# A recommendation tower on one core: eleven instead of twelve tables by one-hot products, a new order of steps, and y stored as rows

### Which function is being tuned?

```python
e = jnp.stack([tbl_0[ids[:, 0]], ..., tbl_26[ids[:, 26]]], axis=1)   # (512, 27, 128)
dot = jnp.einsum('bnd,bmd->bnm', e, e)
z = dot.reshape(512, 27 * 27)[:, idx]          # the 351 pairs i < j
h = jnp.concatenate([z, dense_ctx], axis=1)    # (512, 367)
h = jnp.maximum(h @ W_top1 + b_top1, 0.0)      # W_top1 (367, 512)
h = jnp.maximum(h @ W_top2 + b_top2, 0.0)      # W_top2 (512, 256)
y = h @ W_top3                                 # W_top3 (256, 1)
```

### What was edited?

One table of 1,000 rows moves from the one-hot products to the gathers: 22 half tables instead of 24, and 64 gathers instead of 60, in 16 groups of four rather than groups of 4, 4, 4 and 3 per chunk. In the order, the fourth group, which stood behind the fourth table, stands behind the fifth, nine instead of ten groups stand among the tables, the ninth behind the last of them, and the other seven stand between the later steps. The fourth chunk's fill stands ahead of the third chunk's first layer, so that its flips stand ahead of that layer's work on VectorE. TensorE turns the identity 28 times at its start, into a bank that is not read then. The four y columns are turned into four rows by TensorE, copied by VectorE and stored by one DMA of four rows of 128 numbers.

```diff
--- before.py
+++ after.py
@@ -25,15 +25,15 @@
 
 P = 128
 QUAD = 32
-WHOLE = 12
+WHOLE = 11
 
 
 
 
 
 ORDER = (
-    "wwgwwgwwgwwgwwgwwgwwgwwgwwgwwgwwww"
-    "ffffpggffffTp1gg2ffffTp1g2gffffT1p2T12"
+    "wwgwwgwwgwwwwgwwgwwgwwgwwgwwwwg"
+    "ffffpgffffTp1ggffff2Tp1gg2Tggffffp1T212"
 )
 STEPS = {"w": "whole", "g": "group", "f": "fill", "p": "pack", "T": "tiles", "1": "layer1", "2": "layer2"}
 
@@ -75,6 +75,7 @@
     PARTBUFS = 3
     AHEAD = PARTBUFS - 1
     FILLG = 8
+    WARM = 28
     FILLS = NQ // FILLG
 
     TROWS = tables[0].shape[0]
@@ -149,6 +150,7 @@
         h1_sb = sb("h1_sb", [P, T1, P])
         z_sb = sb("z_sb", [P, 2, H2])
         y_sb = sb("y_sb", [P, CHUNKS])
+        y_rows = sb("y_rows", [CHUNKS, P])
 
         turned_ps = [psum(f"turned_ps{i}", [P, TG, P]) for i in range(2)]
 
@@ -179,6 +181,8 @@
         def h2_ps(c):
 
             return mlp_bank(c, 0)[:, HALF:2 * HALF, :].rearrange("p a b -> p (a b)")
+
+        y_ps = mlp_ps[1][0:CHUNKS, 2, :]
 
         ids_in = sem("ids_in")
         ids_wide_in = [sem(f"ids_wide_in{k}") for k in range(WHOLE)]
@@ -213,6 +217,8 @@
         layer2 = sem("layer2")
         biased = sem("biased")
         y_made = sem("y_made")
+        y_turned = sem("y_turned")
+        y_copied = sem("y_copied")
         y_out = sem("y_out")
         LAYER_IN = 16 * (5 + KT)
 
@@ -272,10 +278,9 @@
                     for t, (lo, hi) in enumerate(DENSE):
                         sp.dma_start(packed_t[PAIRS:KSIZE[t], t, :], dense[lo:hi, :]).then_inc(layer_in, 16)
 
-            for c in range(CHUNKS):
-                sp.wait_ge(y_made, c + 1)
-                sp.dma_start(out[c * P:(c + 1) * P, :], y_sb[:, c:c + 1]).then_inc(y_out, 16)
-            sp.wait_ge(y_out, 16 * CHUNKS)
+            sp.wait_ge(y_copied, 1)
+            sp.dma_start(out.rearrange("(c p) o -> c (p o)", c=CHUNKS), y_rows[:]).then_inc(y_out, 16)
+            sp.wait_ge(y_out, 16)
 
         @block.gpsimd
         def _(pool):
@@ -391,11 +396,15 @@
                 last.then_inc(layer2, 1)
 
             pe.wait_ge(ident_ready, 1)
+            for n in range(WARM):
+                nc.tensor.transpose(mlp_ps[1][:, n % 4, :], ident[:], ident[:])
             steps = {"whole": whole, "group": group, "fill": fill, "tiles": tiles,
                      "layer1": layer1_, "layer2": layer2_}
             for step, x in plan:
                 if step in steps:
                     steps[step](x)
+            pe.wait_ge(y_made, CHUNKS)
+            nc.tensor.transpose(y_ps, y_sb[:], ident[:]).then_inc(y_turned, 1)
 
         def copy_ring(copy, c, q):
 
@@ -489,6 +498,8 @@
                     dve.wait_ge(layer_in, LAYER_IN)
                 if step in steps:
                     steps[step](x)
+            dve.wait_ge(y_turned, 1)
+            nc.vector.tensor_copy(y_rows[:], y_ps).then_inc(y_copied, 1)
 
         @block.scalar
         def _(act):
```

### What does the profiler show before the change?

The page is one execution under the profiler, slowest core; times in us unless marked ns, Lnnn a source line. Parts: engine busy times, 40 slices in busy tenths (PEclk is TensorE's granted clock), DMA queues, the critical chain, the costliest instruction groups (busy, mean ns, idle before and its releaser), DMA issues.

```text
span 124.2 us, 2224 instructions
## 1 busy us (share of the span) xinstructions
PE 93.6 (75%) x904; PEld 78.8 (63%) x904; DVE 80.2 (65%) x83; ACT 68.5 (55%) x93; POOL 63.2 (51%) x67
## 2 busy tenths in 40 slices
PE   0049999999949479969996959899797879379300
PEld 0035788888838267848884949788785879269100
DVE  3199999999999999999910085862582107911200
ACT  4199999999999956889533008190153112511000
POOL 3878878878878878778777777760000000000000
PEclk9999999999999976999999999999999999967985
DMA  2999997785776969941121222211000000000000
GB/s 49 268 371 386 338 206 218 267 225 170 257 210 184 253 173 364 324 117 42 46 58 49 54 59 54 57 42 27 0 0 5 0 0 5 0 0 0 0 0 0
DMA packets 7498, 15.16 MB, mean 122 GB/s; under 512 B 2288, under 2 KB 3056, under 8 KB 7488
## 3 DMA queue, kind: packets, MB, share of 16 engines
q1 hardware_dynamic: 5568, 11.08, 29.0%
q0 software_dynamic: 1920, 3.94, 11.3%
HBM read 15.01 MB, written 0.00 MB: 121 GB/s over the span
## 4 chain that ended last, share of the span: by engine, by line
PE 35%; POOL 28%; issue 10%; DVE 9%; DMA 7%; ACT 4%; DVEq 0%
POOL rows L296 28%; PE prod_ps L353 12%; PE prod_ps L323 6%; DMA rows<-in_tbl,ids_sb 6%; DVE table_sb L420 5%; PE turned_ps L378 4%; PE mlp_ps_dve L390 3%; PE turned_ps L323 3%; PE mlp_ps_dve L378 3%; PE mlp_ps_act L378 2%; DMA ids_sb<-in_ids 1%; PE turned_ps L390 1%; DVE h_sb L438 1%; PE turned_ps L365 1%; ACT packed L402 1%
## 5 line engine op out<-in xcount | busy, mean ns | idle before, releaser
L296 POOL DMA_INDIRECT rows<-in_tbl,ids_sb x60 | 62.5, 1041 | 19.2 <-issue 18.0
L468 DVE TENSOR_TENSOR onehot<-ids_wide,mlp_ps_dve 128x1536 fp32r<-128x1536 int32 x24 | 40.9, 1748 | 3.4 <-DMA ids_wide<-in_ids_whole 3.4
L323 PE MATMUL prod_ps<-onehot,table_hi 128*128 128x512 f32 x64 | 18.7, 416 | 0.0
L323 PE MATMUL prod_ps<-onehot,table_lo 128*128 128x512 f32 x64 | 18.0, 405 | 0.0
L528 ACT ACTIVATE distance<-ids_wide,minus_row_no 128x512 f32<-128x512 int32 x24 | 16.0, 719 | 3.6 <-DMA ids_wide<-in_ids_whole 3.5
L420 DVE STREAM_TRANSPOSE table_sb<-prod_ps 128x864 f32<-128x864 f32 x8 | 8.2, 1061 | 13.8 <-PE prod_ps L353 13.8
L353 PE MATMUL prod_ps<-rows_t 128*59 128x54 f32 x512 | 14.7, 218 | 3.1 <-DVE table_sb L420 1.4
L353 PEld LDWEIGHTS prod_ps<-rows_t 128*59 128x59 f32 x512 | 14.2, 134 | 4.3 <-issue 1.9
L323 PE MATMUL turned_ps<-onehot,table_hi 128*128 128x512 f32 x32 | 10.7, 464 | 8.1 <-ACT table_hi L519 8.1
L460 DVE TENSOR_TENSOR table_lo<-table_sb,table_hi 128x1024 fp32r<-128x1024 f32 x12 | 14.5, 1218 | 0.3 <-ACT table_hi L519 0.3
L323 PEld LDWEIGHTS prod_ps<-onehot,table_lo 128*128 128x128 f32 x64 | 12.6, 197 | 2.8
(11 more groups left out here) (40 smaller groups left out, 83.5 us busy)
## 6 DMA issues: line engine op xcount, KB each, us to landing
table_sb<-in_tbl SPq DMA_DIRECT2D x12, 512.0 KB, 5.3
ids_wide<-in_ids_whole SPq DMA_DIRECT2D x12, 256.0 KB, 4.4
rows<-in_tbl,ids_sb POOLq DMA_INDIRECT x60, 3.5
w_sb<-in_w SPq DMA_DIRECT2D x1, 768.0 KB
w_sb<-in_w SPq DMA_DIRECT2D x1, 512.0 KB
w_sb<-in_w SPq DMA_DIRECT2D x1, 128.0 KB
b_sb<-in_b SPq DMA_DIRECT2D x1, 128.0 KB
out_y<-y_sb SPq DMA_DIRECT2D x4, 0.5 KB
```

The costliest lines, as they stand in the source:

```text
L296: nc.gpsimd.indirect_dma_start(out=rows[:, c % ROWBUFS, slot - WHOLE, :], out_offset=None, in_=tables[slot][:, :], in_offset=bass.Indirect ...
L323: last = nc.tensor.matmul(ps[:].rearrange("d a b -> d (a b)")[:, 0:B], part[:, k % PARTBUFS, b * P:(b + 1) * P], onehot[:, k % PARTBUFS, b ...
L468: nc.vector.tensor_tensor(onehot[:, k % PARTBUFS, blocks[0]:blocks[-1] + 1, :], ids_wide[:, k % TABLEBUFS, :].unsqueeze(1).to_broadcast(sh ...
```

### How fast was the old version?

| what | value |
|---|---|
| median of 3 executions (lowest, highest) | 125.16 us (123.79, 125.27) |
| the profiled execution, and its span | 126.05 us, 124.2 us |
| mean granted TensorE clock in the profile | 0.956 of full speed |
| busy PE / DVE / ACT / POOL | 93.6 / 80.2 / 68.5 / 63.2 us |
| first and last fill start (PE line L353) | 68.23 us, 96.86 us |
| last number of y made | 116.9 us |

### What was predicted before the run?

VectorE's one-hots bound the kernel up to the first fill, then the gathers catch up. About 4 us at the last fill plus a 20 to 17 us way to y bring y 7 us earlier: 118.0 us, between 115.5 and 121.5.

### Did it help?

The kernel now needs 10.4% less time.

The changed kernel takes 111.81 us (median of 4 executions, 111.63 to 112.22) against 125.22 us for the kernel before, measured beside it: a ratio of 0.896, with a 95% interval of 0.889 to 0.903. The profiled execution took 112.22 us, with a span of 110.4 us instead of 124.2.

The account below looks back on a forecast made before the run.

Parts of the forecast that it names:

- one store of four rows gives back about as much: End of the kernel: turning y costs about 0.7 us and the single row store regains about that, which no row settles.
- the last fill: Fourth chunk's fill: starts near 93 us instead of 96.86, about 4 us gained, after gathers moved from about 83.7 to 89.
- a gain for the schedule: Last fill about 4 us earlier and fill to y about 17 instead of 20 us; together y comes 7 us earlier.
- the prediction's own way to a slow kernel: Gathers land after 7 us, TensorE drops its clock between tables; last fill behind 97 us, about 128 us; slower: 0.05.
- the first fill 8 us earlier: End of the one-hot tables: VectorE done at about 57 us, TensorE near 59, first fill near 60 instead of 68.23.
- flips ahead of other work: After the last fill: flips start at once, not 3.5 us later; fill to y about 17 us instead of 20.
- the 28 turns cost nothing: Kernel start: they end before or shortly after the first one-hots and cost nothing VectorE's pace does not hide.

### Why the prediction had the direction right and the size wrong

**The main cause of what was measured.** The larger part of the gain of 13.4 us hangs on the new store of y: with all else changed and only the four column stores put back, the kernel took 124.32 us, almost the time before. With the row store alone in the old kernel it took 119.85 us, about 6 us less than before. So the two halves of the change help each other: the store is worth 5 to 6 us in the old schedule (5.1 us of it between the last number of y and the end of the span) and 12.5 us in the new one. In the profiles, of the 13.8 us by which the span is shorter, 5.0 us lie behind the last number of y, 4.7 us ahead of the last fill and 4.1 us between the two.

**Failed: "one store of four rows gives back about as much" as the turn of y costs, 0.7 us.** The term was 5.7 us: SyncE waited 6.6 us for the last column before and 0.9 us for the rows after, while the turn and the copy took about 0.6 us. The net gain of about 5 us is most of the 6.2 us by which the forecast of 118.0 us was too long; the last fill and the way from it to y, each about 1 us better than forecast, are the rest. The prediction left the term to "no row", but the profile of before had one. The last number of y was made at 116.9 us, the span ended at 124.2 us, and the list of SyncE's waits put 6.6 of these 7.3 us down to that one store.

**Why that store was slow.** It wrote 128 numbers of 4 bytes side by side from 128 partitions. Stored one after another into a scratch tensor, such a column took 7.1 us, the same 128 numbers 512 bytes apart 1.4 us, 128 rows of 512 bytes 1.5 us, and four rows of 512 bytes 1.2 us. So neither the bytes nor the number of pieces made it slow; 128 small writes side by side did, and sixteen (1.3 us) did not. The Trainium skill, page DMA: Bandwidth & Descriptors, section Specifications, says that a DMA engine does a read-modify-write below 512 bytes. The slow column and the fast rows agree with that; the 1.4 us of the numbers 512 bytes apart show that the size alone is not enough here, and the measurement decides.

**Not seen: the new schedule needs the new store.** The forecast added a gain for the schedule and a small one for the store, as if each stood by itself. With columns in the new schedule, the first column leaves at 82.6 us, while the last gathers are under way. These then took a median of 6.9 us to land instead of 2.5, the last fill started 4.25 us late, and TensorE, after two waits of 2.1 us, ran it at half its clock, 5.80 instead of 3.68 us. With the three early columns left out, the gathers landed in 2.5 us again and the kernel took 116.66 us, 7.7 us less than with them. This was the prediction's own way to a slow kernel, gathers landing after 7 us; in the old kernel the first column left only at 85.8 us, when the last gather, issued at 82.3 us, had already landed after 2.6 us. The Trainium skill, same page, section Queues, rings and completion order, says that a completion is signalled by a write that lands only after every earlier write of that DMA engine, across its queues. A gather behind a slow store on the same engine would then be reported late, and the trace agrees, with 6.9 us; it shows the lateness, not the ordering itself.

**Right: the first fill 8 us earlier, by one table less and the new place of the ninth group.** Forecast was a first fill near 60 us; it started at 60.52 instead of 68.23. With twelve tables in the new order it started at 64.91 us and the kernel took 115.99 us. So the table is worth 4.4 us at that place and 4.2 us at the end; the other 3.3 us at that place came with the order. Before, TensorE ran its last tables behind VectorE without a gap; in the new order, with the same twelve tables, it waited 1.0 us for VectorE's last one-hots. The 28 turns have no part in it: without them the first fill started at 60.17 us.

**Right in size, wrong in its reason: the last fill.** Forecast was 93 us, because the gathers would end at 89 us (from 83.7) and decide; it was 92.2 us, and POOL was done with the gathers at 88.2 us (from 83.2). But with twelve tables the last gather was issued 5.1 us earlier and the last fill still started 3.7 us later; and with eleven tables the last gather had landed at 89.8 us, while TensorE's turns of its group began at 90.75 us, behind a copy by ScalarE. The hand-over from chunk to chunk set the last fill: fill, flips, packing, layers and the copies of the groups. Between the third and the fourth fill the new order has one layer 2, one set of tiles and two groups more than the old one, and this stretch took 15.7 us instead of 12.1. There the gain of 7.7 us at the first fill, 8.3 us at the third, fell to 4.7 us. The gathers were nearly late, by about 1 us, but did not decide.

**Right, but with a term unseen: flips ahead of other work.** Forecast was 17 instead of 20 us from the last fill to y; it was 15.95. With the old order at the end the flips started 3.4 us after the fill, the way to y took 18.4 us and the kernel 115.02 us. So the flips are worth 2.5 us of the 4.1 us, a little less than forecast: TensorE still waited 1.65 us for the packing, where it had waited 2.03. The other 1.6 us were the clock, of which the forecast had nothing at this place. In the profile before, the last first layer took 4.54 us and the granted clock was 0.61 from 111 to 114 us; after, it took 2.84 us at 1.0. With the old end, after the same wait of 2.0 us, it took 2.92 us at 1.0, and so it did in the old kernel with the row store alone. So the wait does not bring the lower clock each time, and that the changed kernel was spared it is not shown to come from the change.

**Right: the 28 turns cost nothing.** They bring nothing to the end either: without them the first four products took 2.05 instead of 1.47 us, and the last number of y was made at 107.8 instead of 108.15 us.

### What carries over to other kernels?

Look at the stretch between the last result and the end of the span, and at what the storing queue waits for there: a column of single numbers, one per partition, can cost several microseconds that no engine row shows, and a turn of 0.6 us gives them back. Such small stores also hold up other transfers that are under way, so they hurt most where a schedule brings them forward into the gathers; a change of the store and a change of the schedule are then to be priced together. Taking one part out alone shows what it is worth in that company, and these worths do not add up.

### What was not expected of the hardware?

A store of 512 bytes as 128 numbers side by side took 7.1 us to the next store, and at its repetition a wait of 7.4 us; as numbers 512 bytes apart it took only 1.4 us, though that touches 128 places in memory instead of one. Sixteen numbers side by side took 1.3 us, so the slowness does not grow evenly with the number of pieces. What makes the step between 16 and 128 was not measured.
